# Sorting the tokens of a second MoE's first eight blocks on TensorE instead of through HBM

## The chip, the cores and the metric

One core of a Trainium2 chip runs the whole program. The metric is the device time of one execution in microseconds; three runs were timed before the change, and one more execution was profiled. TensorE multiplies, VectorE (DVE), ScalarE (ACT) and GpSimd (POOL) work on elements, SyncE (SP) issues most DMAs.

## What is computed

A gated cross-attention block with two layers, on 2 x 512 tokens of 128 features: attention and an MoE, then feature-map attention and a second MoE. Only the second MoE matters here. Each token goes to one of eight experts, the one with the largest router weight:

```python
def _L1_ffn_ref(x, Wr, br, W1, b1, W2, b2):
    route_logits = jnp.einsum('bsd,de->bse', x, Wr) + br
    selected_expert = jnp.argmax(jax.nn.softmax(route_logits, axis=-1), axis=-1)
    out = jnp.zeros_like(x)
    for e in range(num_experts):
        h = jax.nn.gelu(jnp.einsum('bsd,dh->bsh', x, W1[e]) + b1[e], approximate=False)
        y = jnp.einsum('bsh,hd->bsd', h, W2[e]) + b2[e]
        out = jnp.where((selected_expert == e)[..., None], y, out)
    return out
x = x + jnp.tanh(g_ffn[1]) * _L1_ffn_ref(_layernorm(x, axis=-1), ...)
```

## The kernel before, in words

The kernel is one hand-written program per engine; the order on each engine is the order of its code, and semaphores tie the engines together. Before the second MoE it computes both attentions and the first MoE, with 1,024 tokens as eight tiles of 128. The normalised tokens stand in `pay` (128 partitions, 8 tiles, 128 normalised features, 128 of the residual, one token number).

The second MoE sorts the tokens by expert so that it need compute only one expert a token. VectorE turns the router's weights into masks, TensorE counts them (L1727, L1730), and VectorE computes from the counts a slot for each token (`slots`, L1220; as integers `slots_i`, L1221). Slots are grouped in 15 blocks of 128, each block with one expert; VectorE computes the expert of each block (`bexp`, L1223 to L1227; as integers `bexp_i`, L1227), its table row for the bias (`oh8`) and the hidden biases (`b1s`, up to L1235). POOL scatters `pay` to a table in HBM, `sorted_tokens`, by slot: eight indirect DMAs of 128 rows (L1405), with one semaphore for the first four and one for the others.

TensorE waits for the block experts (`s_be`) and loads them into fifteen registers (`value_load`, L1733), waits for the first four scatters, issues nine products that only keep its clock up (`busy`), waits for the other four, issues six more, and then transposes the blocks' tokens four blocks at a time (`block_in`, L1740, into PSUM banks 6 and 7). SP loads the sorted rows back: first the normalised halves of all blocks in four loads (L919), then their residual halves with the token numbers in four more (L923). ScalarE copies each group of transposed tokens as 16-bit (`tokens_hi`), VectorE the rest (`tokens_lo`), since every product is made of 16-bit hi and lo parts.

Then TensorE runs the blocks: `block_hidden(b)` (12 products, L1749, two banks), and two blocks behind `block_output(b-2)` (L1758 and L1763, two banks). Between them ScalarE applies the gelu (L1555) and makes the hi copy (L1560), VectorE the lo copy (L1252). VectorE adds the residual (L1261, L1263), and POOL scatters the block's rows to the output (L1412). Before the change, groups 2 and 3 of the tokens are transposed in the first two turns of this loop, and VectorE makes the lo copies of groups 0, 1 and 2 ahead of it.

Of the kernel before, what the change touches and what calls it, by code (L numbers as in the profile page):

```python
# [25 lines left out]
P = 128  # L26
# [23 lines left out]
for _n, _w in (("bo", D), ("gq", HD), ("bq", HD), ("gk", HD), ("bk", HD), ("gx", 2), ("gf", 2),  # L50
               ("fmb", D), ("fcb", D), ("br", E1), ("iota", 8), ("k128", 8), ("before", 64), ("block", NB)):
    ROW[_n] = (_at, _at + _w)
    _at += _w
# [3 lines left out]
def build(nc, x_d, out_d, rows_d, ident_d, tri_d, ctx_d, wq_d, wk_d, wv_d, wo_d, cols_d, fmq_d, unused_d,  # L57
          wgate_d, wdown_d, wrouter_d, fcw_d, wr_d, w1_d, b1_d, w2_d, b2_d):
    with ExitStack() as ctx:
# [130 lines left out]

        xs_d = nc.dram_tensor("sorted_tokens", (NB * P, ROWW), F32, kind="Internal").ap()
# [52 lines left out]
        s_id = sem("token_ids")  # L244
        s_ii = sem("slot_ids")
# [642 lines left out]
        def _(sp):  # L888
# [28 lines left out]
            for q in range(4):  # L917
                b0, b1 = 4 * q, min(4 * q + 4, NB)
                sp.dma_start(xs_rows[:, b0:b1, 0:D], xs_d[b0 * P:b1 * P, 0:D].rearrange("(b p) d -> p b d", p=P))\  # L919
                  .then_inc(s_xl[q], 16)  # L920
            for q in range(4):
                b0, b1 = 4 * q, min(4 * q + 4, NB)
                sp.dma_start(xs_rows[:, b0:b1, D:ROWW], xs_d[b0 * P:b1 * P, D:ROWW].rearrange("(b p) d -> p b d", p=P))\  # L923
                  .then_inc(s_xr[q], 16)
# [9 lines left out]
        def _(dve):  # L934
# [266 lines left out]
            ln_scale(3, 1)  # L1201
            gates_dve(dve, 1, link)
# [19 lines left out]

            link(dve.tensor_tensor(boh[:], row("block").unsqueeze(2).to_broadcast([P, NB, E1]),  # L1223
# [4 lines left out]
            dve.tensor_scalar(oh8[:], bexp[0:E1, 1], cols[0:E1, 4:5], None, ALU.is_equal).then_inc(s_oh, 1)  # L1228
            link(dve.tensor_tensor(boh[:], row("iota").unsqueeze(1).to_broadcast([P, NB, E1]),
# [13 lines left out]
            for q in range(3):  # L1243
                tokens_lo(q)
            for b in range(NB + 2):
                if b == 1:
                    tokens_lo(3)
# [6 lines left out]
                if b >= 2:  # L1254
# [5 lines left out]
                    y = ps[:, 2 + b % 2, 0:2 * D].rearrange("p (v n) -> p v n", v=2)  # L1260
# [6 lines left out]
        def _(pool):  # L1267
# [130 lines left out]

            for e in range(E1):
# [20 lines left out]
        def _(act):  # L1420
# [115 lines left out]
            features_act(act, weights_hi, lambda: inverse(2, 1), lambda: inverse(3, 0))  # L1536
            ln_act(act, 3, 0)
            inverse(3, 1)
            ln_act(act, 3, 1)
# [10 lines left out]
            for b in range(NB):  # L1550
# [10 lines left out]
                if b < 2:  # L1561
                    tokens_hi(b + 2)

        @block.tensor
        def _(pe):
# [165 lines left out]
            last.then_inc(s_cum, 1)  # L1731
            pe.wait_ge(s_be, 1)
# [111 lines left out]
```

## Time and profile before

| | before |
|---|---|
| three runs, median (lowest, highest) | 362.14 us (361.57, 364.44) |
| the profiled execution | 361.61 us, of which 359.8 us span from the first to the last instruction |
| mean granted TensorE clock | 0.92 |
| busy: TensorE, weight loads, VectorE, ScalarE, POOL | 307.8, 159.0, 247.0, 182.4, 162.8 us |

In the rows below, times count from the span's start. "idle before" or the square brackets behind a row tell how long the engine had waited and what ended the wait; "issue" is time in which the engine waited for nothing that the profile shows. Register, branch and semaphore instructions are not shown as busy. PEclk is the granted clock as a share of 2.4 GHz.

### The profile page before, as it was taken

The page shows a single profiled execution, that of the slowest core. Times are in us where ns is not written, and L with a number is a line of the kernel's source. Part 1 is how long each engine was busy: PE and PEld are TensorE (multiplying, and loading weights), DVE is VectorE, ACT ScalarE, POOL GpSimd, SP SyncE. Part 2 cuts the span into 40 slices and gives each one's busy share as a digit, 9 for nine tenths or more (in the row PEclk, how much of TensorE's full clock was granted, in tenths as well). Part 3 has the DMA queues.
Part 4 walks back from the last instruction along what each step waited for, and adds up shares of the span by engine and source line. Part 5 has one row for each costly group of instructions (what it writes and reads, how often), then busy time and mean ns, then how long its engine had stood idle before and what let it go on. Part 6 is the DMA issues. An engine that isn't in the chain of part 4 may idle for free.

```text
span 359.8 us, 5963 instructions
## 1 busy us (share of the span) xinstructions
PE 307.8 (86%) x2000; PEld 159.0 (44%) x2000; DVE 247.0 (69%) x676; ACT 182.4 (51%) x368; POOL 162.8 (45%) x188
## 2 busy tenths in 40 slices
PE   0989899877999999999879999999999996068992
PEld 0334444443344444646744444433335264036881
DVE  5997979785677777437569899566667655214773
ACT  3255865943766666350169532554451611019990
POOL 4731954790977788866001100432231500710665
PEclk9989999955999999999988999999999996579996
DMA  7920000320000000300000000012223000262100
GB/s 229 311 62 0 0 3 0 114 76 3 1 2 2 0 3 2 117 2 4 0 0 2 1 2 1 2 59 64 60 74 104 0 2 0 88 182 69 32 28 5
DMA packets 13742, 15.35 MB, mean 43 GB/s; under 512 B 2944, under 2 KB 10123, under 8 KB 13584
## 3 DMA queue, kind: packets, MB, share of 16 engines
q1 hardware_dynamic: 12848, 13.38, 12.4%
q0 software_dynamic: 864, 1.58, 1.3%
q8 instruction: 17, 0.28, 0.3%
q14 instruction: 13, 0.11, 0.1%
HBM read 13.28 MB, written 4.01 MB: 48 GB/s over the span
## 4 chain that ended last, share of the span: by engine, by line
PE 43%; DVE 8%; POOL 6%; issue 6%; ACT 4%; DMA 1%; POOLq 0%; ACTq 0%; DVEq 0%
PE ps L1701 6%; PE ps L635 5%; POOL el L551 4%; PE ps L453 4%; PE ps L673 2%; PE ps L1749 2%; PE ps L647 2%; PE ps L668 2%; PE ps L1763 2%; DVE qT L763 2%; PE ps L678 2%; PE ps L656 2%; PE ps L622 2%; PE ps L351 2%; PE ps L446 1%
## 5 line engine op out<-in xcount | busy, mean ns | idle before, releaser
L551 POOL TENSOR_TENSOR el<-e,eh 128x512 f16<-128x512 f32 x40 | 45.5, 1158 | 21.4 <-ACT eh L541 20.6
L538 ACT ACTIVATE e<-ps 128x512 f32<-128x512 f32 x40 | 24.8, 619 | 29.3 <-PE ps L401 14.9
L763 DVE TENSOR_REDUCE qT<-ps 128x2 f32<-128x308 f32 x64 | 26.9, 469 | 17.6 <-PE ps L635 17.6
L1396 POOL TENSOR_TENSOR big<-stage,big 128x512 f16<-128x512 f32 x16 | 18.4, 1170 | 41.2 <-ACT big L1534 41.2
L563 DVE TENSOR_REDUCE mx<-ps 128x2 f16<-128x308 f32 x64 | 27.8, 480 | 8.8 <-PE ps L382 8.3
L635 PE MATMUL ps<-kT,big 64*128 64x308 f32 x128 | 27.8, 467 | 1.1 <-DVE qT L763 0.8
L1412 POOL DMA_INDIRECT out<-work,ids_i x15 | 16.7, 1111 | 24.9 <-DVE work L1263 17.7
L351 PE MATMUL ps<-ident 128*128 128x512 f16 x49 | 15.4, 459 | 14.1 <-issue 13.5
L1573 PE MATMUL ps<-stage,ctxT 128*128 128x512 f32 x48 | 23.9, 642 | 1.6 <-DVE work L1076 1.2
L541 ACT ACTIVATE eh<-ps 128x512 f16<-128x512 f32 x40 | 25.0, 624 | 0.0
L1701 PE MATMUL ps<-big,work 128*128 128x512 f16 x96 | 22.8, 394 | 2.4 <-DVE work L1123 2.4
L396 PE MATMUL ps<-qT,kT 128*128 128x512 f16 x64 | 20.1, 404 | 4.0 <-ACT eh L541 4.0
L635 PEld LDWEIGHTS ps<-kT,big 64*128 64x128 f32 x128 | 13.0, 184 | 22.8 <-DVE qT L763 15.6
L1313 POOL TENSOR_TENSOR big<-work,big 128x252 f16<-128x252 f32 x32 | 20.2, 661 | 4.3 <-ACT big L1476 4.3
L382 PE MATMUL ps<-kT,qT 128*128 128x154 f16 x128 | 17.0, 256 | 5.7 <-ACT qT L517 2.3
L1388 POOL TENSOR_TENSOR pay<-pay,work 128x128 f32<-128x128 f32 x7 | 3.0, 435 | 38.5 <-DVE work L1164 38.5
L733 ACT ACTIVATE big<-ps,fbias,cols 128x512 f32<-128x512 f32 x8 | 6.2, 778 | 23.5 <-PE ps L622 23.5
L1555 ACT ACTIVATE stage<-ps,b1s 128x128 f32<-128x128 f32 x60 | 17.0, 366 | 1.7 <-PE ps L1749 1.6
L1450 ACT ACTIVATE work<-ps 128x512 f32<-128x512 f32 x24 | 13.3, 589 | 8.1 <-PE ps L1573 8.0
L382 PEld LDWEIGHTS ps<-kT,qT 128*128 128x128 f16 x128 | 9.9, 104 | 16.8 <-ACT qT L517 5.9
L1405 POOL DMA_INDIRECT sorted_tokens<-pay,slots_i x8 | 7.9, 988 | 20.6 <-DVE slots_i L1221 18.5
L1573 PE MATMUL ps<-stage,el 128*128 128x512 f32 x32 | 16.8, 649 | 0.1
(267 smaller groups left out, 718.9 us busy)
## 6 DMA issues: line engine op xcount, KB each, us to landing
stage<-w_in SPq DMA_DIRECT2D x16, 256.0 KB, 2.9
sorted_tokens<-unused_in SPq DMA_DIRECT2D x1, 1927.5 KB, 12.8
stage<-wdown_in SPq DMA_DIRECT2D x1, 1024.0 KB, 5.0
work<-sorted_tokens SPq DMA_DIRECT2D x3, 258.0 KB, 5.0
work<-sorted_tokens SPq DMA_DIRECT2D x3, 256.0 KB, 3.3
stage<-wk_in SPq DMA_DIRECT2D x1, 512.0 KB, 3.3
pay<-x_in SPq DMA_DIRECT2D x1, 512.0 KB, 7.4
stage<-wv_in SPq DMA_DIRECT2D x1, 512.0 KB, 8.2
```

What stands on the lines that cost most here:

```text
L351: pe.matmul(ps[:, bank, :], ident16[:], ident16[:].unsqueeze(1).to_broadcast([P, N // P, P]), start=True, stop=True)
L382: last = pe.matmul(ps[:, half, u * M:u * M + M], qT[:, g % 3, j, t * P:t * P + P], kT[:, 0, b, h, 0:M], start=True, stop=True)
L396: last = pe.matmul(ps[:, s_bank(n), :], kT[:, w, b, h, 0:KA], qT[:, g % 3, slot, :], start=(w == 0), stop=(w == 1))
L538: act.activation(e32[:, slot, :], ps[:, s_bank(i), :], ACT.Exp).then_inc(s_e, 1)
L541: act.activation(eh[:, it % 2, slot, :], ps[:, s_bank(i), :], ACT.Exp).then_inc(s_eh, 1)
L551: pool.tensor_tensor(el[:, g % 2, slot, :], e32[:, slot, :], eh[:, g % 2, slot, :], ALU.subtract).then_inc(s_el, 1)
L563: dve.tensor_reduce(mx0[:, g % 2, 2 * half:2 * half + 2, j], ps[:, half, 0:2 * M].rearrange("p (u m) -> p u m", u=2), AX.X, ALU.max).then_ ...
L635: pe.matmul(ps[:, max_bank(TB * g + t, u), 0:2 * M], qT1[lo:hi, g, t * P:t * P + P], kb[lo:hi, g, 2 * u:2 * u + 2, 0:M], start=True, stop= ...
L763: dve.tensor_reduce(mx1[:, g % 2, t, 2 * u:2 * u + 2], ps[:, max_bank(TB * g + t, u), 0:2 * M].rearrange("p (j m) -> p j m", j=2), AX.X, A ...
L1313: last = pool.tensor_tensor(qs[:, t, h:h + G, 1, 0:HD - 1], qn[:, t % 2, h:h + G, 0:HD - 1], qs[:, t, h:h + G, 0, 0:HD - 1], ALU.subtract)
L1573: pe.matmul(pair(n)[:, half, :], x, w[:, half * 512:half * 512 + 512], start=True, stop=True)\
L1701: last = pe.matmul(ps[:, 2 * (t % 2) + u, :], hh0[:, c, a, t * P:(t + 1) * P], wds[:, w, c, u * 512:u * 512 + 512], start=(n == 0), stop=( ...
```

## The change

For blocks 0 to 7 the tokens that TensorE multiplies no longer come back from HBM. ScalarE and VectorE split `pay` into 16-bit hi and lo (`xt`). POOL makes the numbers 0 to 1,023 as 16-bit (`slot16`). For each tile and each group of four blocks VectorE compares the group's 512 numbers with the tile's slots (`picks_of`): a 128x512 table of zeros and ones. TensorE multiplies the token tile by the table and sums over the eight tiles, hi and lo (`picked`, 16 products of 128x512): what comes out is the group's tokens, sorted and transposed, in the PSUM bank where the transposes had put them. The scatter to HBM stays, for blocks 8 to 14 and for all residuals. Groups 2 and 3 are transposed in turns 4 and 5 of the block loop and their lo copies made in turns 6 and 7. SP's loads of the normalised halves of groups 0 and 1 are gone, and the others are ordered anew. `block_output` goes round four banks in place of two. The clock-keeping products ahead of the blocks are gone. The row of constants grows by 128 numbers (`place`).

```diff
+            for u in range(2):
+                dve.wait_ge(s_th, u + 1)
+                tiles = slice(TB * u, TB * u + TB)
+                dve.tensor_tensor(xt[:, 1, tiles], pay[:, tiles, 0:D], xt[:, 0, tiles], ALU.subtract).then_inc(s_tl, 1)
             gates_dve(dve, 1, link)
...
             dve.tensor_copy(slots_i[:], slots[:]).then_inc(s_sl, 1)
+            def picks_of(q):
+                for t in range(T):
+                    dve.tensor_scalar(picks[q][:, t, :], slot16[:, 512 * q:512 * q + 512], slots[:, t:t + 1], None,
+                                      ALU.is_equal).then_inc(s_pk, 1)
+
+            dve.wait_ge(s_si, 1)
+            picks_of(0)
...
             dve.tensor_copy(bexp_i[:], bexp[0:1, 1]).then_inc(s_be, 1)
             dve.tensor_scalar(oh8[:], bexp[0:E1, 1], cols[0:E1, 4:5], None, ALU.is_equal).then_inc(s_oh, 1)
+            picks_of(1)
...
-            for q in range(3):
-                tokens_lo(q)
+            tokens_lo(0)
+            tokens_lo(1)
             for b in range(NB + 2):
-                if b == 1:
-                    tokens_lo(3)
+                if b in (6, 7):
+                    tokens_lo(b - 4)
...
+            pool.tensor_tensor(slot16[:].rearrange("p (b r) -> p b r", b=8), row("k128").unsqueeze(2).to_broadcast([P, 8, P]),
+                               row("place").unsqueeze(1).to_broadcast([P, 8, P]), ALU.add).then_inc(s_si, 1)
             for e in range(E1):
                 weights_lo(e)
...
+            def tokens_split(u):
+                act.wait_ge(s_xn, T * 3 + TB * (u + 1))
+                tiles = slice(TB * u, TB * u + TB)
+                act.activation(xt[:, 0, tiles], pay[:, tiles, 0:D], ACT.Copy).then_inc(s_th, 1)
+
             ln_act(act, 3, 0)
+            act.wait_ge(s_u1, GT)
+            tokens_split(0)
             inverse(3, 1)
+            tokens_split(1)
             ln_act(act, 3, 1)
...
-                if b < 2:
-                    tokens_hi(b + 2)
+                if b in (4, 5):
+                    tokens_hi(b - 2)
...
+            def picked(q):
+                for t in range(T):
+                    pe.wait_ge(s_pk, T * q + t + 1)
+                    for v in range(2):
+                        last = pe.matmul(ps[:, 6 + q, :], xt[:, v, t, :], picks[q][:, t, :], start=(t == 0 and v == 0),
+                                         stop=(t == T - 1 and v == 1))
+                last.then_inc(s_bt, 1)
+
+            pe.wait_ge(s_tl, 2)
+            picked(0)
             pe.wait_ge(s_be, 1)
             expert = [pe.value_load(bexp_i[0:1, b:b + 1], min_val=0, max_val=E1 - 1) for b in range(NB)]
...
-                if b >= 2:
-                    pe.wait_ge(s_ye, b - 1)
+                if b >= 4:
+                    pe.wait_ge(s_ye, b - 3)
...
-            pe.wait_ge(s_sc[0], 16 * TB)
-            busy(pe, 0, 9)
-            pe.wait_ge(s_sc[1], 16 * TB)
-            busy(pe, 0, 6)
+            picked(1)
             pe.wait_ge(s_wl, 2 * E1)
             pe.wait_ge(s_oh, 1)
             pe.wait_ge(s_b2, 2)
-            block_in(0)
-            block_in(1)
             for b in range(NB + 2):
                 if b < NB:
                     if b % 4 == 0:
                         pe.wait_ge(s_bl, b // 4 + 1)
                     block_hidden(b)
-                if b < 2:
-                    block_in(b + 2)
+                if b in (4, 5):
+                    block_in(b - 2)
```

TensorE's instructions between the counting of the masks (L1730 before) and the first block's products, before the change. `TENSOR_LOAD bexp_i` and the two register instructions (ISA) behind it stand there fifteen times, once for each block; L351 are the clock-keeping products, L1740 the transposes of the first eight blocks.

```order
L1730 MATMUL ps<-maskb,onesb 128x8 x8
L1733 TENSOR_LOAD bexp_i
L1733 ISA x2
...
L351 MATMUL ps<-ident 128x512 x15
L1740 MATMUL ps<-ident,work 128x128 x8
L1749 ISA
L1749 MATMUL ps<-kT,big 128x128 x2
```

The same place after it (L1771 are the products with the tables; `el` and `work` hold the tables of the two groups, `eh` the split tokens):

```order
L1765 MATMUL ps<-maskb,onesb 128x8 x8
L1771 MATMUL ps<-el,eh 128x512 x16
L1778 TENSOR_LOAD bexp_i
L1778 ISA x2
...
L1771 MATMUL ps<-work,eh 128x512 x16
L1794 ISA
L1794 MATMUL ps<-kT,big 128x128 x2
```

The fillers and transposes have gone; the fifteen register loads now stand between the two groups of products.

VectorE's instructions from the slots (L1220) on, before:

```order
L1220 TENSOR_REDUCE slots<-gt 128x8
L1221 CAST slots_i<-slots 128x8
L1223 TENSOR_TENSOR boh<-rows,e 128x120
L1225 TENSOR_REDUCE bexp<-boh 128x15
L1226 TENSOR_SCALAR bexp<-bexp 128x15
L1227 CAST bexp_i<-bexp 1x15
L1228 TENSOR_SCALAR oh<-bexp,cols 8x15
L1229 TENSOR_TENSOR boh<-rows,bexp 128x120
```

And after:

```order
L1236 TENSOR_REDUCE slots<-gt 128x8
L1237 CAST slots_i<-slots 128x8
L1241 TENSOR_SCALAR el<-slot,slots 128x512 x8
L1247 TENSOR_TENSOR boh<-rows,e 128x120
L1249 TENSOR_REDUCE bexp<-boh 128x15
L1250 TENSOR_SCALAR bexp<-bexp 128x15
L1251 CAST bexp_i<-bexp 1x15
L1252 TENSOR_SCALAR oh<-bexp,cols 8x15
L1241 TENSOR_SCALAR work<-slot,slots 128x512 x8
L1254 TENSOR_TENSOR boh<-rows,bexp 128x120
```

The first eight tables stand ahead of the block experts, the other eight behind them.

SP's last DMAs, before (`work` holds the sorted rows; 128 columns are the normalised half, 129 the residual half with the token number):

```order
L913 DMA stage<-w_in 128x512
L914 DMA stage<-w_in 128x512
L919 DMA work<-sorted_tokens 128x4x128 x3
L919 DMA work<-sorted_tokens 128x3x128
L923 DMA work<-sorted_tokens 128x4x129 x3
L923 DMA work<-sorted_tokens 128x3x129
```

And after:

```order
L928 DMA work<-sorted_tokens 128x4x129
L928 DMA work<-sorted_tokens 128x4x128
L928 DMA work<-sorted_tokens 128x4x129
L928 DMA work<-sorted_tokens 128x3x128
L928 DMA work<-sorted_tokens 128x4x129
L928 DMA work<-sorted_tokens 128x3x129
```

Two of the eight loads have gone, and the first one is now a residual half.

## Rows read from the trace of the kernel before

**Rows 1.** Stretches: us; busy PE, PEld, DVE, ACT, POOL; PEclk, DMA share, GB/s

```profile
305.00:310.00 5.00, 0.00 (x0) 0.00 (x0) 3.41 (x14) 0.00 (x0) 3.27 (x4) 0.58 0.15 53
...
335.00:340.00 5.00, 5.00 (x61) 4.01 (x59) 3.63 (x10) 4.85 (x15) 3.18 (x4) 1.00 0.14 42
```

**Rows 2.** The chain of waits that ended last: start, us, what

```profile
305.35 0.18 DVE slots_i L1221
...
309.83 2.94 DMA sorted_tokens<-pay,slots_i
312.78 3.90 issue
316.68 4.76 PE ps L351 x15
...
323.38 1.13 PE ps L1749 x12
```

**Rows 3.** Timeline of VectorE: start, us, line, operation, out<-in

```profile
306.26 0.16 DVE L1227 CAST bexp_i<-bexp 1x15 uint32<-1x15 f32 x1
306.34 0.22 DVE L1228 TENSOR_SCALAR oh<-bexp,cols 8x15 f16<-8x15 f32 x1
```

**Rows 4.** DMA queues from 306 to 317 us (all of them): packets, MB, share

```profile
q0 software_dynamic: 384, 1.05, 27.0%
```

**Rows 5.** Groups of VectorE's instructions by line and form: busy us, mean ns

```profile
L1252 DVE TENSOR_TENSOR kT<-stage,kT 128x512 f16<-128x512 f32 x15 | 10.4, 691 | 5.2 <-ACT kT L1560 5.2
...
L519 DVE COPY qT<-ps 128x1024 f16<-128x1024 f16 x8 | 5.5, 691 | 4.5 <-PE ps L418 3.7
...
L1217 DVE TENSOR_SCALAR e<-e 128x8 f32<-128x8 f32 x1 | 0.2, 164 | 0.0
```

**Rows 6.** Stretches of one us: us, PE busy (x), PEclk, DMA share, GB/s

```profile
316.00:317.00 1.00, 0.32 (x1) 0.50 0.37 132
...
319.00:320.00 1.00, 1.00 (x5) 0.77 0.88 243
```

**Rows 7.** Timeline of TensorE's weight loads: one ahead of a clock-keeping product

```profile
317.50 0.15 PEld L351 LDWEIGHTS ps<-ident 128*128 128x128 f16 x1 [0.28 <-issue]
```

**Rows 8.** Timeline of TensorE, ScalarE and VectorE in the first blocks

```profile
324.40 0.63 PE L1740 MATMUL ps<-ident,work 128*128 128x128 f32 x4
...
324.87 0.91 PE L1749 MATMUL ps<-kT,big 128*128 128x128 f16 x12
...
325.77 0.63 ACT L1560 ACTIVATE kT<-stage 128x512 f16<-128x512 f32 x1
...
326.92 0.69 DVE L1240 TENSOR_TENSOR kT<-ps,kT 128x512 f16<-128x512 f32 x1 [3.08 <-ACT kT L1545]
327.52 0.68 DVE L1252 TENSOR_TENSOR kT<-stage,kT 128x512 f16<-128x512 f32 x1
...
328.26 0.28 PE L1758 MATMUL ps<-b2hl,oh 8*128 8x256 f16 x1 [1.22 <-DVE kT L1252]
```

**Rows 9.** Of the page: GB/s in 40 slices; a DMA of the start, KB, us

```profile
GB/s 229 311 62 0 0 3 0 114 76 3 1 2 2 0 3 2 117 2 4 0 0 2 1 2 1 2 59 64 60 74 104 0 2 0 88 182 69 32 28 5
...
rows<-rows_in SPq DMA_DIRECT2D x1, 373.5 KB, 5.6
```

**Rows 10.** Timeline of POOL, TensorE, ScalarE and VectorE ahead of the slots

```profile
232.62 2.27 POOL L1396 TENSOR_TENSOR big<-stage,big 128x512 f16<-128x512 f32 x2 [4.87 <-ACT big L1534]
...
295.88 1.06 PE L351 MATMUL ps<-ident 128*128 128x512 f16 x2
296.13 0.60 ACT L813 ACTIVATE e<-ps 128x512 f32<-128x512 f32 x1 [2.31 <-PE ps L805]
...
298.75 0.23 DVE L844 TENSOR_TENSOR gt<-ps,rows 128x64 f32<-128x64 f32 x1 [3.19 <-PE ps L826]
```

**Rows 11.** SP's loads of the residual halves (L923): issue times, time to landing

```profile
L923 SPq DMA_DIRECT2D work<-sorted_tokens x4: 487/507/1357, 319.8 to 321.4; - x4
...
DMA to landing us min/median/max: 4.7/5.2/5.5
```

More of the change, by code:

```diff
@@ L50 @@
 for _n, _w in (("bo", D), ("gq", HD), ("bq", HD), ("gk", HD), ("bk", HD), ("gx", 2), ("gf", 2),
-               ("fmb", D), ("fcb", D), ("br", E1), ("iota", 8), ("k128", 8), ("before", 64), ("block", NB)):
+               ("fmb", D), ("fcb", D), ("br", E1), ("iota", 8), ("k128", 8), ("before", 64), ("block", NB), ("place", P)):
     ROW[_n] = (_at, _at + _w)
@@ L189, in build @@
         b1s = sb("b1s", [P, NB, HC1])
+        slot16 = sb("slot16", [P, 2 * 512], F16)
+        xt = eh_flat[:, 0:T * D].bitcast(F16).rearrange("p (v t d) -> p v t d", v=2, t=T)
+        picks = tuple(f.bitcast(F16).rearrange("p (t n) -> p t n", t=T)
+                      for f in (el[:].rearrange("p z a b -> p (z a b)").bitcast(F32)[:, 0:T * 256], work[:, 6144:8192]))
         xs_d = nc.dram_tensor("sorted_tokens", (NB * P, ROWW), F32, kind="Internal").ap()
@@ L244, in build @@
         s_id = sem("token_ids")
+        s_si = sem("slot_numbers")
+        s_th = sem("tokens_hi")
+        s_tl = sem("tokens_lo")
+        s_pk = sem("tokens_picked")
         s_ii = sem("slot_ids")
@@ L916, in _, with load @@
             sp.wait_ge(s_sc[1], 16 * TB)
-            for q in range(4):
+            def load(q, lo, hi, landed):
                 b0, b1 = 4 * q, min(4 * q + 4, NB)
[L919 to L924, printed above, removed]
+                sp.dma_start(xs_rows[:, b0:b1, lo:hi], xs_d[b0 * P:b1 * P, lo:hi].rearrange("(b p) d -> p b d", p=P))\
+                  .then_inc(landed[q], 16)
+            load(0, D, ROWW, s_xr)
+            load(2, 0, D, s_xl)
+            load(1, D, ROWW, s_xr)
+            load(3, 0, D, s_xl)
+            load(2, D, ROWW, s_xr)
+            load(3, D, ROWW, s_xr)
             sp.wait_ge(s_fin, 16 * NB)
@@ L1754, in block_output @@
                 pe.wait_ge(s_h1l, b + 1)
-                if b >= 2:
-                    pe.wait_ge(s_ye, b - 1)
-                y = ps[:, 2 + b % 2, 0:2 * D].rearrange("p (v n) -> p v n", v=2)
-                pe.matmul(ps[:, 2 + b % 2, 0:2 * D], oh8[:, b:b + 1].to_broadcast([E1, P]),
+                if b >= 4:
+                    pe.wait_ge(s_ye, b - 3)
+                y = ps[:, 2 + b % 4, 0:2 * D].rearrange("p (v n) -> p v n", v=2)
+                pe.matmul(ps[:, 2 + b % 4, 0:2 * D], oh8[:, b:b + 1].to_broadcast([E1, P]),
                           b2hl[:].rearrange("e v n -> e (v n)"), start=True, stop=False)
@@ L1797, in laid_out @@
                     ("br", f["L1_ffn_br"]), ("iota", np.arange(8)), ("k128", P * np.arange(8)),
-                    ("before", np.tril(np.ones((8, 8)), -1).reshape(-1)), ("block", np.arange(NB))):
+                    ("before", np.tril(np.ones((8, 8)), -1).reshape(-1)), ("block", np.arange(NB)), ("place", np.arange(P))):
         row[0, ROW[name][0]:ROW[name][1]] = v
```

2 lines of the change are left out of this document (1 added, 1 removed).

## The prediction

> **What bounds the kernel now.** I read the profile in four steps. First the busy time by stretch of the last 60 us: the block loop at 335 to 340 us keeps TensorE busy 5.00 of 5.00 us, but from 305 to 310 us TensorE does nothing and VectorE 3.4 us [rows 1]. So what can be won lies between the slot numbers (ready at 305.35 + 0.18 = 305.53) and the first product of the first block at 323.38 [rows 2]: 17.9 us in which tokens go to HBM by scatter and come back sorted. Second, the chain of waits through that hole: four scatters, the last of them landed at 309.83 + 2.94 = 312.77, then 3.90 us of "issue", then 15 clock-keeping products for 4.76 us, then transposes, the hi and lo copies and the first block [rows 2].
>
> The third look is at those 3.90 us, on which everything below rests. TensorE's program waits there only for the scatters, which had landed. What else stands in its program at that place: fifteen register loads (one per block, L1733, each followed by two register instructions), behind a wait for the block experts. Those were written at 306.26 + 0.16 = 306.42 [rows 3]. From 306.42 to 316.68 are 10.26 us, 0.684 us for each of the fifteen. Register instructions are not shown as busy, so "issue" is how they would look. The other cause that I could think of, instructions fetched late, has no row: between 306 and 317 us the only queue that moved anything is POOL's [rows 4]. I take it that the loads bind there, hidden until 312.8 us behind the scatters and visible for the last 3.9 us.
>
> The Trainium skill (DMA: Bandwidth & Descriptors, section Latency and other measured facts) puts the floor of a `tensor_load` at about 600 ns. By that figure fifteen would take an estimated 9.0 us, 1.3 us less than by the rows, and the sum below would come out at 361.0; the trace's 0.684 us is not far above the page's floor.
>
> Fourth, what the first blocks of the loop wait for [rows 8], and the start of the kernel [rows 9].
>
> **What changes, and its price.** The scatter no longer feeds blocks 0 to 7. Their sorted, transposed tokens come from two groups of 16 products, each 128x512, with tables that VectorE makes. But the fifteen register loads stay on TensorE's instruction stream, now between the first group and the second, still behind the block experts; and VectorE computes these after the first eight tables. So the new path to block 0 is: first eight tables, block experts, fifteen loads, second group, block 0.
>
> *Tables.* Eight 128x512 comparisons, 16-bit in and out. No row shows one. From below: 164 ns for a tensor-scalar on 8 elements, nearly all fixed. From above: 691 ns for 512 elements at one element a step. The nearest by type is a 16-bit copy, 1,024 elements in 691 ns [rows 5]: less the fixed 0.155 us, 0.52 ns an element, so 0.155 + 0.27 = 0.42 us. Where no wait stands between them, an instruction starts some 0.08 us before the last one ends (306.34 against 306.42 [rows 3]). So 0.34 us each, 2.7 us for eight; ends 0.7 us (0.08 each) and 4.9 us (0.61 each). I take 2.7.
>
> The skill (VectorE: DVE Perf Modes, section The perf-mode tier table) lets a tensor-scalar on 16-bit data in SBUF run four elements a cycle. By its 693 ns for 2,048 elements I estimate 0.29 us for 512 and 1.6 us for eight tables; the sum would be 361.2.
>
> *Loads.* The block experts come at 306.42 + 2.7 = 309.1 and the loads end at 309.1 + 10.26 = 319.4. The first group of products (from about 306.0, when the first table is made) is queued before and runs beside them, about 5 us, so it costs nothing here; the cover is some 8 us.
>
> *Second group.* TensorE has then idled from about 311 to 319.4. In the row of 305 to 310 us, with no product, the mean granted clock is 0.58 [rows 1], and the clock is at 0.50, its 1.2 GHz level, when products start at 316.68; it rises within 319 to 320 us [rows 2, 6]. The 15 clock-keeping products have the same 128x512 size and the same cold start and took 4.76 us [rows 2]; the sixteenth adds some 0.2, half of the 0.15 + 0.28 = 0.43 us from one weight load to the next at the half clock [rows 7]. So 5.0 us: to 324.4. Bounds: 16 at 0.21, 3.4 us, if the clock is up; 16 at 0.43, 6.9 us, if it stays down. Block 0 starts some 0.1 later, at 324.5, against 323.38 before: **+1.1 us**.
>
> So the clock-keeping products, the transposes and the wait for the scatter are gone from the path (323.38 - 316.68 = 6.70 us), and tables and second group (2.7 + 5.0 + 0.1 = 7.8) stand in their place.
>
> *The loop.* The first block's hi activations were there at 325.77 + 0.63 = 326.40, but VectorE copied the third group's lo tokens first (326.92), so the lo activations began at 327.52, 1.1 us late, and TensorE idled 1.22 us before the first output [rows 8]. After, the activations go first, and the first outputs are not held by two banks: I count those 1.1 and, an estimate, 0.3: -1.4. Against it, the seven transposes of blocks 8 to 14 filled that idle time before; now they stand in blocks 4 and 5, where TensorE is packed. The four took TensorE from 324.40 to the next product at 324.87, 0.47 us [rows 8], the other three in proportion 0.35: +0.8. Together **-0.6** (ends -1.4 and +0.8).
>
> *The start.* The row constants grow by 128 columns, 373.5 to 437.5 KB, on a load for which the kernel's first instructions wait. At the 229 to 311 GB/s of the first slices [rows 9] that is **+0.25 us** (0 if it is absorbed).
>
> *At nothing.* POOL's slot table of 128x1024 costs about what its next two additions of 128x512 cost, 2.27 us, and falls in the 4.87 us of idle ahead of them; VectorE's two subtractions (0.69 each [rows 5]) fall in 3.19 us of idle; ScalarE's second split (about 0.6) may push L813 from 296.13 by 0.1 to 0.2, and TensorE's fillers run to 295.88 + 1.06 = 296.94 while L813 ended at 296.73 [rows 10]. Uncovered, these would be 2.3, 1.4 and 0.2 us. SP's loads now go residuals 0, tokens 2, residuals 1, tokens 3, then the rest. Behind tokens 2 TensorE queues the third output and sixth hidden product, from about 332; before, the last of all eight loads was issued at 321.4 and landed by 326.9 [rows 11]. Cover 5 us, whatever the scatters lose beside the new tables.
>
> **Sum:** +1.1 - 0.6 + 0.25 = +0.7 us on the profiled execution's 361.61, **362.3 us**. The median of the three runs is 362.14 (361.57 to 364.44), so this is no change that can be told.
>
> **Rivals.**
> 1. *The loads are not what took 3.90 us, or run free beside products.* Then VectorE sets the start: from 305.4 its 3.4 us of this stretch [rows 1], 5.4 of tables for both groups and 0.8 for the lo copy end at 315.0; block 0 starts some 8.4 us sooner: 361.6 - 8.4 - 0.6 + 0.25 = 352.9. For it: no row names the loads. Against it: the wait that stands there was over at 312.77, and nothing else fills the gap [rows 2, 4].
> 2. *The tables run at one element a step:* 4.9 in place of 2.7, 364.5, slower than before by 0.8%. It decides above 1% of the time before from (3.6 - 0.7) / 8 = 0.36 more a table, 0.70 us. Against: 16-bit data.
> 3. *The register loads wait until the queued products have run* (about 311, not 309.1): +2, 364.2, slower than before too. If the loads start later than 309.4 or so, this side is decided. The trace has no load behind a product.
> 4. *Tables nearly free, or the clock still high:* 1.1 to 2.1 us less, 360.2 to 361.2. For it: a type that VectorE copies at twice the step rate may go faster still; against it: the clock was down after each long hole.
>
> **How the numbers follow.** About 1% (3.6 us) is what a measurement of this kernel tells from no change. Chances: the forecast with its own spread (361.2 to 363.5) 45 in 100; rival 4, 19; rival 3, 12; rival 2, 8; rival 1, 14; the remaining 2, several of 2, 3 and a slow clock together. Range 359.8 to 365.5: it leaves out rival 1 and the stacked costs, and takes in nearly all of each unknown's bounds taken singly. Faster by over 1%: rival 1 and a little of 4, 0.15. Slower by over 1% (above 365.8): part of 2, 3 and the stack, 0.07. Same: 0.78.
>
> **What would show it.** Right: on TensorE a hole of some 8 us of "issue" between the two groups of 16 products, ending some 10.3 us after the block experts; the second group beginning at the half clock; block 0 within 2 us of 323.4; the first output without its 1.2 us wait. Wrong: a second group that follows the first within a microsecond or two (rival 1), tables above 0.6 us (rival 2), a hole that begins only at the end of the first group and still lasts 10 us (rival 3), or block loops that wait for SP's loads.

## The result, and the profile after

The changed kernel's median is 360.89 us (359.19 to 365.06, twenty runs), that of the kernel before beside it 362.32 us: a ratio of 0.9951 [0.9933, 0.9968], 1.2 to 2.4 us less. Ratios, here and below, leave out the few executions that ran in the chip's slower state, and need not be the quotient of the two medians. The time lies within the range and within 1%, but on the other side of no change than the forecast of 362.3 us, which was a little slower than before. The profiled executions took 361.61 and 360.36 us.

The chain of waits of the changed kernel (start, us, what), where [rows 2] stood:

```profile
304.36 0.17 DVE slots_i L1237
304.53 2.17 DVE el L1241 x8
...
309.86 8.15 issue
318.02 5.22 PE ps L1771 x16
323.24 0.69 PE ps L1794 x12
...
324.00 1.15 ACT stage L1590 x4
325.15 0.02 issue
325.18 0.63 ACT kT L1595
```

The path is the one that the prediction drew: tables, 8 us of "issue", a second group of sixteen products, block 0. VectorE's timeline has the sizes [rows 3]:

```profile
304.44 2.27 DVE L1241 TENSOR_SCALAR el<-slot,slots 128x512 f16<-128x512 f16 x8
...
307.46 0.16 DVE L1251 CAST bexp_i<-bexp 1x15 uint32<-1x15 f32 x1
307.54 0.22 DVE L1252 TENSOR_SCALAR oh<-bexp,cols 8x15 f16<-8x15 f32 x1
307.68 2.17 DVE L1241 TENSOR_SCALAR work<-slot,slots 128x512 f16<-128x512 f16 x8
```

and TensorE's has the hole and the first blocks [rows 8]:

```profile
304.93 4.93 PE L1771 MATMUL ps<-el,eh 128*128 128x512 f16 x16 [2.76 <-DVE el L1241]
318.02 5.22 PE L1771 MATMUL ps<-work,eh 128*128 128x512 f16 x16 [8.16 <-issue]
323.07 1.50 PE L1794 MATMUL ps<-kT,big 128*128 128x128 f16 x24
325.28 1.13 PE L1794 MATMUL ps<-kT,big 128*128 128x128 f16 x12 [0.71 <-ACT stage L1590]
326.59 0.28 PE L1803 MATMUL ps<-b2hl,oh 8*128 8x256 f16 x1 [0.17 <-DVE kT L1277]
```

Eight tables take 2.27 us. From the block experts (307.46 + 0.16 = 307.62) to the second group are 10.40 us, 0.69 for each register load. The second group takes 5.22 us, beginning at the half clock. TensorE waits 0.17 us before the first output where it waited 1.22.

By stretch, 305 to 310 us is now filled with tables and the first group (TensorE's hole comes behind it), and the loop is as packed as before [rows 1] (us; busy PE, PEld, DVE, ACT, POOL; PEclk, DMA share, GB/s):

```profile
305.00:310.00 5.00, 4.86 (x16) 1.71 (x16) 4.90 (x21) 0.10 (x1) 4.39 (x3) 0.74 0.15 54
335.00:340.00 5.00, 5.00 (x61) 3.90 (x59) 4.73 (x12) 4.90 (x16) 3.15 (x3) 1.00 0.08 26
```

VectorE went from 3.63 to 4.73 us of 5 there, its idle time used up by the lo copies of blocks 8 to 14, made ahead of the loop or in its second turn before.

### The profile page after: what moved, and what is told of

Its sections match the earlier page's. It is cut to its first block, busy times and chain, and to the rows that moved or that the text cites. A ratio compares the mean times of both kernels' runs of the same rounds, so it can differ in the third digit from the quotient of the medians.

```text
span 358.5 us, 6000 instructions
## 1 busy us (share of the span) xinstructions
PE 309.1 (86%) x2009; PEld 158.1 (44%) x2009; DVE 252.0 (70%) x694; ACT 183.1 (51%) x370; POOL 166.6 (46%) x189
## 4 chain that ended last, share of the span: by engine, by line
PE 38%; DVE 9%; issue 8%; ACT 8%; POOL 5%; POOLq 0%; ACTq 0%; DVEq 0%
PE ps L1736 6%; PE ps L644 5%; ACT stage L1590 5%; POOL el L560 4%; PE ps L462 4%; PE ps L682 2%; PE ps L656 2%; PE ps L677 2%; DVE qT L772 2%; PE ps L687 2%; PE ps L665 2%; PE ps L631 2%; PE ps L1771 1%; PE ps L455 1%; PE ps L452 1%
## 5 line engine op out<-in xcount | busy, mean ns | idle before, releaser
L772 DVE TENSOR_REDUCE qT<-ps 128x2 f32<-128x308 f32 x64 | 26.9, 469 | 17.6 <-PE ps L644 17.6
L1608 PE MATMUL ps<-stage,ctxT 128*128 128x512 f32 x48 | 24.7, 662 | 1.4 <-DVE work L1088 1.2
L1432 POOL DMA_INDIRECT sorted_tokens<-pay,slots_i x8 | 10.2, 1280 | 20.6 <-DVE slots_i L1237 18.5
L391 PEld LDWEIGHTS ps<-kT,qT 128*128 128x128 f16 x128 | 9.9, 104 | 17.6 <-ACT qT L526 5.9
L1608 PE MATMUL ps<-stage,el 128*128 128x512 f32 x32 | 15.7, 612 | 0.2 <-DVE vc L1106 0.2
L1608 PEld LDWEIGHTS ps<-stage,ctxT 128*128 128x128 f32 x48 | 9.7, 211 | 14.0 <-issue 9.1
## 6 DMA issues: line engine op xcount, KB each, us to landing
sorted_tokens<-unused_in SPq DMA_DIRECT2D x1, 1927.5 KB, 13.5
```

The lines of the kernel that those rows point to most:

```text
L391: last = pe.matmul(ps[:, half, u * M:u * M + M], qT[:, g % 3, j, t * P:t * P + P], kT[:, 0, b, h, 0:M], start=True, stop=True)
L772: dve.tensor_reduce(mx1[:, g % 2, t, 2 * u:2 * u + 2], ps[:, max_bank(TB * g + t, u), 0:2 * M].rearrange("p (j m) -> p j m", j=2), AX.X, A ...
L1608: pe.matmul(pair(n)[:, half, :], x, w[:, half * 512:half * 512 + 512], start=True, stop=True)\
```

## The experiments

Times named below as "block 0" count from the start of `slots_i` to the first hidden product; "the loop" counts from that product to the start of the last output scatter (33.06 us before, 32.07 after).

### Are the register loads what the hole is made of?

First the fifteen loads were only moved: three ahead of the second group, five behind it, one behind each hidden product.

```diff
-            expert = [pe.value_load(bexp_i[0:1, b:b + 1], min_val=0, max_val=E1 - 1) for b in range(NB)]
+            load_experts(3)
...
             picked(1)
+            load_experts(5)
...
                     block_hidden(b)
+                    load_experts(1)
```

> The changed kernel, with the fifteen register loads apart: three ahead of the second group of products, five behind it, one behind each of the hidden products of the next blocks. Nothing else moves. Theory (the 8.16 us of issue between the two groups are these loads): the second group follows the tables, the hole of 8.16 us shrinks below 1 us, and the first block starts 8 to 9.6 us sooner relative to the slots; but tokens 2 and residuals 0 then come too late (tokens 2 landed at about 324.3 in the changed kernel, wanted at about 321.5), which gives back some 3 us: 354 to 356. Rival (the hole is something else, such as the clock, the products' end or a late fetch): the hole stays and the time is that of the changed kernel, 360 to 362.

354.76 us, 0.9817 [0.9775, 0.9859]. In its chain of waits the second group follows the first, at the full clock, and block 0 begins 9.46 us after the slot numbers in place of 18.71.

```profile
310.55 3.62 PE ps L1771 x16
314.33 1.25 PE ps L1800 x12
```

So the loads are the hole. The loop grew to 35.23 us: part of the gain was given back. The clock may have a part in that, as it is at 0.50 in this loop from 319 to 322 us. The same spreading in the kernel before (four ahead of the fillers, four behind them, one behind each hidden product) shows the part of the loads:

> The kernel before, with the fifteen register loads apart: four where they were, four behind the clock-keeping products, the others behind the hidden products. Theory (there they were hidden behind the scatters up to 312.8 and after that mostly behind the loads from HBM, which land at about 321): the clock-keeping products start at about 313 in place of 316.7, but the first block only 0 to 0.5 us sooner: 361.8 to 362.3. Rival (the 3.90 us lie on the path in full): 358.4.

362.41 us, 1.0016 [0.9987, 1.0045], a little above the range expected. With a load behind each hidden product TensorE stands idle some 0.5 us ahead of the output behind it; the profile puts that down to VectorE's lo copy. The loop is 35.40 us in place of 33.06. The kernel before with one row load and none in the loop (below), with the clock at 0.50 from 323 to 326 us as here, has a loop of 33.48: 1.9 us of the 35.40 are the seven loads'. Its timeline:

```profile
330.44 0.28 PE L1764 MATMUL ps<-b2hl,oh 8*128 8x256 f16 x1 [0.44 <-DVE kT L1252]
...
332.88 0.27 PE L1764 MATMUL ps<-b2hl,oh 8*128 8x256 f16 x1 [0.55 <-DVE kT L1252]
```

At its start the spread kernel gained only some 0.4 us on the profile of before: block 0 at 17.62, with the transposes now waiting for tokens from memory:

```profile
320.74 1.42 PE L1746 MATMUL ps<-ident,work 128*128 128x128 f32 x8 [1.62 <-DMA work<-sorted_tokens]
```

One load of the whole row, in place of fifteen loads, leaves none in the loop. In the changed kernel:

```diff
-            expert = [pe.value_load(bexp_i[0:1, b:b + 1], min_val=0, max_val=E1 - 1) for b in range(NB)]
+            expert = nc.values_load_multi_w_load_instructions(bexp_i[0:1, 0:NB], engines=[pe.engine], min_val=0, max_val=E1 - 1)[1]
```

> The changed kernel with one register load of all fifteen block experts in place of fifteen loads of one; nothing else differs. If a load costs its 0.69 us for each trip to memory and a row of fifteen needs few trips, the registers are there by about 309 us, before the second eight tables end (309.85 in the changed kernel). Then the second group follows the first as it did with the loads spread, block 0 begins 9.3 to 9.6 us after the slot numbers (18.7 in the changed kernel), and the loop has no load in it: 24.6 us from the first gelu to the last, plus up to 1.3 for a lower clock that now falls into the loop, plus up to 2 if TensorE waits behind the fifth hidden product for tokens 2, which land some 20 us after the slot numbers in the changed kernel. Time 352.5 to 355.5. If each of the fifteen values is read by itself, whatever the instruction, nothing changes: 360.9.

356.40 us, 0.9866 [0.9824, 0.9908], above the range expected. The hole shrank from 8.16 to 3.89 us, but did not close: 6.4 us from the block experts (307.71 + 0.16 = 307.87) to the second group. The loop is 32.07 us, as in the changed kernel, and TensorE waited for no tokens in it. In its timeline:

```profile
314.25 5.31 PE L1771 MATMUL ps<-work,eh 128*128 128x512 f16 x16 [3.89 <-issue]
```

The same row without the instructions that test each value's bounds (two a value):

```diff
-... min_val=0, max_val=E1 - 1)[1]
+... min_val=0, max_val=E1 - 1, skip_runtime_bounds_check_because='...')[1]
```

> The run with one row of fifteen, without the two register instructions that check each value's bounds (the values are held to their range by the minimum ahead of them; thirty instructions less). If these make up most of the 6.4 us from the block experts to the second group, the registers are there within 1 to 3 us and the second group follows the tables: block 0 at 9.5 to 11 us after the slot numbers, 351.5 to 353.5. If each value's read is what takes 0.43 us, it stays at 14.8 us and 356.4; in between, the share of each can be read from the hole.

The hole closed: the second group began at 311.00, at the end of the first, and block 0 at 9.07 us. But the time is 356.14 us, 0.9837 [0.9799, 0.9875], above the 351.5 to 353.5 expected and no better than with the checks, though two of the six executions took 353.7 and 353.9. In the profiled one (356.11) the loop is 36.44 us, 4.37 more than in the changed kernel. Most of that is a wait: TensorE now comes to the transposes of blocks 8 to 11 before their tokens are back from memory (waits of TensorE: us in total, times, longest):

```profile
PE ps L1785 <- DMA work<-sorted_tokens: 3.4, 1, 3.4
```

Behind the wait, from 326 to 330 us, the mean granted clock is 0.57; in the changed kernel it is 1.00 from 322 us to the end of the loop.

Between the two, a row of four ahead of the second group and eleven behind it:

```diff
+            load_experts(4)
...
             picked(1)
+            load_experts(NB - 4)
```

> The changed kernel with the block experts loaded as two rows: four values ahead of the second group, eleven behind it, beside its products. By the run with one row of fifteen (6.4 us from the block experts to the first product that followed, 0.43 a value) the four take 1.7 us and are there when the second eight tables end; the second group follows the first at the high clock, 3.6 us as with the loads spread, and the eleven (4.7 us) end about 1 us after it. Block 0 begins 10 to 10.8 us after the slot numbers (14.78 with one row, 18.71 in the changed kernel), the loop has no load in it, 24.6 to 26 us from the first gelu to the last: 352 to 353.5. If a load waits for the products queued ahead of it, block 0 begins at 13 or later and the time is 355 or more.

353.17 us, 0.9784 [0.9745, 0.9823]: the best of these versions, 7.8 us under the kernel before beside it (361.19 x 0.0216). Block 0 at 10.38 us, the loop 32.85 us, of which 0.9 is a wait for the same tokens.

The transposes of blocks 8 to 14 two turns later, on top of the run with one checked row:

```diff
-                if b in (4, 5):
-                    block_in(b - 2)
+                if b in (6, 7):
+                    block_in(b - 4)
```

> The run with one load, and the transposes of blocks 8 to 14 two turns later (turns 6 and 7; lo copies in VectorE's turns 7 and 9). If the tokens loaded from memory (20 us after the slot numbers) hold the loop at turn 4 once block 0 begins early, this gives back that wait: 0.5 to 2 us below the run with one load, 352 to 353.5. If nothing waits for them there, it is the same as that run within 0.5 us, or slower where the hidden product of block 8 then waits for its lo copy.

356.77 us, 0.9857 [0.9833, 0.9882], so no gain over 356.40, and not the 352 to 353.5 that a wait for tokens would have given back: with checked loads nothing waited for the tokens at turn 4, and now the hidden product of block 8 waits 1.1 us for its lo copy:

```profile
PE ps L1794 <- DVE kT L1265: 1.1, 1, 1.1
```

### What the removed piece was worth

With one row load, or with no clock-keeping products, the kernel before shows what stands behind each of them.

> The kernel before with one register load in place of fifteen. The prediction took 3.90 us of its hole for the visible part of the loads: by that block 0 starts up to 3.9 us earlier, 358.4. The look at the kernel before with its loads spread speaks for another: its transposes waited for the sorted tokens to land in memory until some 0.5 us before the place where the loads had let them go, so the loads hide a round trip that ends nearly with them. By that block 0 gains 0.4 to 0.7 us and the loop, without loads in it, keeps its length: 361.5 to 362.0. If the loop then still grows by 2 us as it did with the loads spread, it was not the loads in it but the clock or the later tokens: 363 to 364.

360.75 us, 0.9979 [0.9954, 1.0003], not told from no change, and a little below the range expected; block 0 at 17.79 us, the loop 33.48. TensorE's timeline: the fillers now run early, and TensorE waits for scatters and tokens.

```profile
312.89 3.53 PE L351 MATMUL ps<-ident 128*128 128x512 f16 x9 [9.66 <-DMA sorted_tokens<-pay,slots_i]
317.94 1.47 PE L351 MATMUL ps<-ident 128*128 128x512 f16 x6 [1.52 <-DMA sorted_tokens<-pay,slots_i]
321.08 0.63 PE L1740 MATMUL ps<-ident,work 128*128 128x128 f32 x4 [1.67 <-DMA work<-sorted_tokens]
```

```diff
             pe.wait_ge(s_sc[0], 16 * TB)
-            busy(pe, 0, 9)
             pe.wait_ge(s_sc[1], 16 * TB)
-            busy(pe, 0, 6)
```

> The kernel before without its fifteen clock-keeping products (a wait for the scatters stays). The prediction counted their removal as 4.76 us off the path. If what stands behind them is the landing of the sorted tokens in memory, which in the run with one register load came some 15.6 us after the slot numbers, then TensorE waits for it instead, the transposes and the first hidden products run at the half clock (some 1 us longer in all), and block 0 begins 17.5 to 18.8 us after the slot numbers: 361 to 362.5, no gain beyond 1 us. If the products alone set the start, block 0 begins 3 to 5 us earlier, and the time is 357 to 359.

360.39 us, 0.9978 [0.9954, 1.0002], not told from no change either; block 0 at 18.06 us, again set by the tokens:

```profile
318.73 1.94 PE L1740 MATMUL ps<-ident,work 128*128 128x128 f32 x8 [17.65 <-DMA work<-sorted_tokens]
```

So in the kernel before, two paths ran to block 0: the trip through memory, 17.6 to 18.1 us after the slot numbers, and the loads with the fillers behind them. Which of them ended last, and by how much, the repeats tell. The kernel before, three more times, and the changed one twice more:

> The kernel before once more, for a second profiled execution. In the pair of profiles at hand the changed kernel had its slot numbers 1.0 us earlier, and that is most of the 1.25 us between them. If that is where this execution's clock phases fell (the other runs put the slot numbers at 303.97 to 305.42 us, kernels with the change and without mixed), this one lies anywhere in that stretch, with block 0 17.7 to 18.3 us behind the slot numbers and 25.2 to 25.5 us from the first gelu to the last. If the change itself makes the stages ahead of it shorter, it lies at 305.2 to 305.5. Time 361.9 to 362.4.

361.91 us, 1.0021 [0.9996, 1.0046], as a kernel against itself should. But block 0 came at 19.33 us, not at the 17.7 to 18.3 expected.

> The changed kernel once more. Slot numbers anywhere from 304.0 to 305.4 if the 1.0 us ahead of them was the execution's own, within 304.2 to 304.6 if it belongs to the change; block 0 18.6 to 18.8 us behind them, 24.5 to 24.6 us from the first gelu to the last, so that the stages the change touches come to +0.7 and -0.6 to -1.0 against the kernel before again. Time 360.6 to 361.2.

360.26 us, 0.9974 [0.9952, 0.9996].

> The kernel before a third time, one look. The clock-keeping products took 4.76 us in the execution that the prediction rests on, 6.06 in the second one and 6.15 in the run with four banks; the two longer ones began at 314.64 and 315.31 us, the shorter one at 316.68. If their length hangs on where the clock comes up, not on the kernel, this execution again gives 4.7 to 6.2, longer the earlier they begin, and the first block begins at 322.6 to 323.4 us from the span's start whatever the slot numbers' time. If 4.76 is the rule, block 0 begins 18.0 us after the slot numbers.

> The kernel before a fourth time, one look; the same expectation as for the third.

> The changed kernel a third time, one look: second group 5.2 to 5.5 us, block 0 18.6 to 19.0 us after the slot numbers and at 322.5 to 323.2 us from the span's start; 24.55 us from the first gelu to the last.

363.87, 362.66 and 359.44 us, one execution each. The fillers were not longer the earlier they began, as was expected: the third execution's began at 317.45, last of all, and took 6.19 us. Start of `slots_i`, length of the products ahead of block 0 (fifteen fillers before, the sixteen of the second group after), block 0 and the loop, from the timelines, in us:

| execution | `slots_i` at | products | block 0 | loop |
|---|---|---|---|---|
| before, of the prediction | 305.35 | 4.76 | 18.03 | 33.06 |
| before, second | 303.31 | 6.06 | 19.33 | 33.14 |
| before, third | 306.11 | 6.19 | 19.46 | 33.12 |
| before, fourth | 304.87 | 6.31 | 19.59 | 33.02 |
| after, first | 304.36 | 5.22 | 18.71 | 32.07 |
| after, second | 303.64 | 5.49 | 18.95 | 32.08 |
| after, third | 303.40 | 5.35 | 18.84 | 32.08 |

The chain of the third execution of before, and TensorE's stretches in it (us, PE busy, PEclk, DMA share, GB/s):

```profile
313.34 4.11 issue
317.45 6.19 PE ps L351 x15
```

```profile
319.00:320.00 1.00, 1.00 (x4) 0.50 0.28 48
...
322.00:323.00 1.00, 1.00 (x4) 0.50 1.10 285
323.00:324.00 1.00, 1.00 (x8) 0.94 1.15 293
```

In the execution that the prediction read, the clock rose at 319 to 320 us, about 3 us after the fillers began at 316.68 [rows 6]. In this one it rose at 323, some 5.6 us after they began at 317.45. So 4.76 us was the exception among the four. Two more kernels here have the same fifteen fillers behind the same loads, the one with four output banks (chain of waits) and the one with tables that nobody reads (timeline), both below:

```profile
315.31 6.15 PE ps L351 x15
```

```profile
316.51 4.70 PE L356 MATMUL ps<-ident 128*128 128x512 f16 x15 [13.49 <-issue]
```

So two of six were short. What decides between the two lengths no run shows.

The slot numbers come at 303.3 to 306.1 us in the eight profiles without the change's preparations (mean 304.7), and at 303.4 to 305.4 in the ten with them (mean 304.5), so the 1.0 us by which they came earlier in the first pair of profiles (305.35 and 304.36) need not be the change's.

### What the loop's part is made of

The changed kernel with two output banks in place of four:

```diff
-                if b >= 4:
-                    pe.wait_ge(s_ye, b - 3)
-                y = ps[:, 2 + b % 4, 0:2 * D]...
+                if b >= 2:
+                    pe.wait_ge(s_ye, b - 1)
+                y = ps[:, 2 + b % 2, 0:2 * D]...
```

> The changed kernel with block_output on two banks again. Theory (the loop's gain of 1.2 us comes with the banks, since outputs no longer wait for the sums of two blocks before): 0.7 to 1.2 us slower than the changed kernel, 361.6 to 362.1, and waits of 0.6 to 0.7 us on the sums come back at the last outputs. Rival (the gain is from the moved lo copies alone): as the changed kernel, 360.9.

360.77 us, 0.9967 [0.9935, 0.9999], not the 361.6 to 362.1 expected. The loop is 32.53 us, 0.46 longer than with four, by a wait that the changed kernel does not have in its loop (waits of TensorE):

```profile
PE ps L1803 <- DVE work L1288: 1.7, 3, 0.7
```

And the kernel before with four:

> The kernel before with block_output on four banks, nothing else. Theory (banks alone shorten the loop a little, since its start is set by the lo copies of the tokens that stand ahead of the first block's): 0.3 to 0.7 us faster than before, 361.6 to 362.0. Rival (banks are the whole gain of the change): 1.4 us faster, 360.9.

361.18 us, 0.9965 [0.9938, 0.9991]; its loop is 32.60 us, 0.46 shorter, and the same wait (1.6 us in three before) is gone. The banks are worth 0.46 us of the loop in either kernel. The medians can't tell so little: by them the banks would be the whole gain in the kernel before and nothing in the changed one.

### The preparations alone

The kernel before with all that the change prepares (row constants, `slot16`, the split, sixteen tables, here all behind the block experts), and none of its products: the tables are not read.

```diff
             dve.tensor_scalar(oh8[:], bexp[0:E1, 1], cols[0:E1, 4:5], None, ALU.is_equal).then_inc(s_oh, 1)
+            dve.wait_ge(s_si, 1)
+            for q in range(2):
+                for t in range(T):
+                    last = dve.tensor_scalar(picks[:, t, :], slot16[:, 512 * q:512 * q + 512], slots[:, t:t + 1], None,
+                                             ALU.is_equal)
```

> The kernel before with the preparations of the change but not its products: 128 more columns of row constants, the table of slot numbers on GpSimd, the split of the tokens on ScalarE and VectorE, and sixteen tables on VectorE, all of them behind the block experts; nobody reads the tables, blocks 0 to 7 still come through memory. In the changed kernel one scatter took 3.23 us in place of 0.96 while VectorE made eight tables. If tables hold a scatter until they end, the second or third scatter ends here about 1 us after the sixteenth table, the last one 3.3 to 3.7 us later than in the kernel before, and with it the loads, the first block and the end: 365.3 to 366.2. If the long scatter had another cause, and the preparations are hidden: 362.1 to 362.6, with at most the 0.25 us that the prediction gave to the start.

362.19 us, 1.0003 [0.9981, 1.0025]. One scatter is long here too, the first (POOL's timeline), and the last of the eight begins 2 us later after the slot numbers than before (11.49 against 9.54):

```profile
305.67 2.97 POOL L1423 DMA_INDIRECT sorted_tokens<-pay,slots_i  x1 [18.47 <-DVE slots_i L1230]
308.94 1.05 POOL L1423 DMA_INDIRECT sorted_tokens<-pay,slots_i  x1 [0.30 <-issue]
```

The tokens from memory come later by as much: block 0 at 19.57 us, with a wait of 1.43 us for them. That is where the loads and fillers put it in three of four executions of the kernel before (19.33 to 19.59), which fits medians that agree. So the time is the one that was expected without a hold, but not for that reason: the scatters are held beside tables, by 2 us and not 3.5, and the other path hides it.

## Why the prediction was wrong

**What held.** The third look: the fifteen loads bind. 10.40 us was measured for 10.26. Moved, they let block 0 come 9.25 us sooner (18.71 to 9.46): the hole of 8.16 us is gone, and the second group, at the full clock, takes 3.62 us in place of 5.22. The first group of products runs beside them. The Trainium skill (DMA: Bandwidth & Descriptors, section Latency and other measured facts) has a floor of about 600 ns a load; at 0.69 us a load the trace lies above it, and agrees. The second group began at the half clock and took 5.22 to 5.49 us for the 5.0. *Tables* were 2.27 us for the 2.7, 0.4 less, and the estimate from the Trainium skill's page (VectorE: DVE Perf Modes, section The perf-mode tier table), 1.6 us, was 0.7 too low (its own terms, eight of 0.29 less 0.08, give 1.7). Nothing of what was costed at nothing shows as a wait, the scatters' delay neither: the last one began 11.88 us after the slot numbers where it had 9.54, and the cover of the loads from memory took it. The signs that the prediction named came, block 0 at 323.07 us among them; none of them measured the piece that was taken away.

**The step that failed** is the price of the piece removed ahead of block 0: "the clock-keeping products, the transposes and the wait for the scatter are gone from the path (323.38 - 316.68 = 6.70 us)". Its first term, 4.76 us, was read from one execution, and its length hangs on when the clock rises. In the three other executions of the same kernel it was 6.06 to 6.31 us, so that 8.0 to 8.3 us go off the path, not 6.70, for some 7.5 of tables and second group (2.3 + 5.2; block 0 begins 5.05 to 5.32 us after the group does). The prediction had the bounds of that clock in hand for the piece it added (3.4 to 6.9 us) and gave none to the piece it took away. Block 0 comes at 18.83 us on the mean of three executions after, against 19.10 of four before: -0.3 in place of **+1.1** (-0.15 if a third of the executions are short, as two of the six were). Against the one execution that the prediction read, 18.03, it comes 0.7 later: there the sum was near, and the sample was not.

**Sizes that were off.** *The loop:* -1.0 (the mean of 33.09 to that of 32.08) for **-0.6**, and not by the terms of the sum. The banks' 0.46 us stands for the 0.3. The first output's wait went as told (1.22 to 0.17), but it was not worth its 1.1, and the transposes did not cost their 0.8: both were priced on TensorE, and here ScalarE sets the pace. Its copies of the hi activations (L1560 before, L1595 after) follow each other in 1.69 us, the four gelu instructions of a block between them, all through the loop after the change and in its first blocks before it; they take longer there only where a hi copy of the tokens of blocks 8 to 14 (L1545, L1580) stands between them. ScalarE's timeline before, where the wait of 1.22 us ended at 328.26 and left no gap on it:

```profile
325.77 0.63 ACT L1560 ACTIVATE kT<-stage 128x512 f16<-128x512 f32 x1
326.31 0.58 ACT L1545 ACTIVATE kT<-ps 128x512 f16<-128x512 f32 x1
...
327.95 0.63 ACT L1560 ACTIVATE kT<-stage 128x512 f16<-128x512 f32 x1
328.49 0.47 ACT L1545 ACTIVATE kT<-ps 128x384 f16<-128x384 f32 x1
...
330.02 0.63 ACT L1560 ACTIVATE kT<-stage 128x512 f16<-128x512 f32 x1
```

and after:

```profile
325.18 0.63 ACT L1595 ACTIVATE kT<-stage 128x512 f16<-128x512 f32 x1
...
326.87 0.63 ACT L1595 ACTIVATE kT<-stage 128x512 f16<-128x512 f32 x1
...
331.94 0.63 ACT L1595 ACTIVATE kT<-stage 128x512 f16<-128x512 f32 x1
332.48 0.58 ACT L1580 ACTIVATE kT<-ps 128x512 f16<-128x512 f32 x1
...
334.12 0.63 ACT L1595 ACTIVATE kT<-stage 128x512 f16<-128x512 f32 x1
334.65 0.47 ACT L1580 ACTIVATE kT<-ps 128x384 f16<-128x384 f32 x1
...
336.19 0.63 ACT L1595 ACTIVATE kT<-stage 128x512 f16<-128x512 f32 x1
```

The steps are 2.18 and 2.07 us around the two token copies in either kernel, so moving them cost ScalarE nothing. The kernel before with four banks still has the first wait, 1.24 us, and a loop of 32.60: beside the banks, all that the change does to the loop is worth 0.53 us. Some 0.3 of that lies ahead of the first gelu, which began 1.22 us after the first hidden product (324.60 and 323.38) and now begins 0.93 after it (324.00 and 323.07); the rest no run parts. *The start:* nothing for **+0.25**. The load of the row constants took 5.6 to 6.0 us with 373.5 KB [rows 9], over four executions, and 5.6 to 5.9 with 437.5 KB, over three. VectorE's first instruction on them began at 6.81 to 7.21 us before and at 6.82 to 7.08 after. In the first profile after:

```profile
rows<-rows_in SPq DMA_DIRECT2D x1, 437.5 KB, 5.6
```

**The sum by measured terms:** -0.3 at block 0, -1.0 in the loop, 0 at the start: -1.3 us for +0.7 (-1.15 by two short of six). The two comparisons measured -1.2 to -2.4 and -0.1 to -1.7 us (0.9974 [0.9952, 0.9996]). It leaves nothing that needs another cause, though differences under a microsecond in the stages ahead of the slot numbers could not be told: those move by up to 3 us from one execution to the next.

**The rivals.** The first (loads free) is refuted by 10.40 us of hole, and the time that it gave, 352.9, is what the kernel reaches where most of the loads lie beside products: 353.17. The second and third (slow tables, loads waiting for queued products) did not come. The time of the fourth, 360.2 to 361.2, is the one that came, but not its mechanism: the tables were not nearly free and the clock was low. That a removed piece could be worth more than the row showed was no rival at all.

**What the change left on the table.** In the kernel before, the loads lay beside the trip through memory, by which alone block 0 would begin 1.0 to 1.5 us sooner than the mean of 19.10: taking the loads or the fillers away alone moved it to 17.6 to 18.1 us, and the time by no more than can be told. The change took the trip through memory off the path of the first eight blocks and left the loads on it. Only both together give the 7 to 8 us.

## What to carry to other kernels

A stretch that began at a low clock had no single length here (4.70 to 6.31 us for the same fifteen products): before pricing the removal of such a stretch, read it in several executions, and give what is taken away the same two bounds as what is put in. Where a hole has two causes that end nearly together, an edit of one of them shows nothing; look for what ends second, and for how much later it would have to be to count. Before pricing an engine's wait, look at whether the engine that sets the pace stops for it: TensorE's 1.22 us did not stop ScalarE here. Load registers as a row, ahead of the place that needs them and beside work that doesn't.

## What the runs showed of the hardware

- The granted clock rose about 3 us after TensorE began again in one execution of the kernel before, and about 5.6 us after in another, with the same instructions and the same 13.5 us of idle ahead. Fifteen products of 128x512 took 4.70 to 6.31 us for that, over six executions.
- One register load takes 0.69 us with the two instructions that test its bounds. A row of fifteen took 6.4 us with thirty such instructions. Without them the row was there by 311.00, when the second group began in step with the end of the first, at most 2.4 us after the block experts (308.48 + 0.16 = 308.64): the tests are 4 us or more of the 6.4, at least 0.13 us each. The shorter hole bought no time in the median here, since the memory's tokens were next (3.4 us of wait).
- One scatter of 0.96 us took 3.23 us beside tables, in all the profiles of the changed kernel:

```profile
306.38 0.96 POOL L1432 DMA_INDIRECT sorted_tokens<-pay,slots_i  x1 [0.30 <-issue]
307.65 3.23 POOL L1432 DMA_INDIRECT sorted_tokens<-pay,slots_i  x1 [0.30 <-issue]
311.19 0.96 POOL L1432 DMA_INDIRECT sorted_tokens<-pay,slots_i  x1 [0.30 <-issue]
```

It ended 1.03 us after the second eight tables (307.68 + 2.17 = 309.85). The Trainium skill (SBUF — State Buffer, section SBUF: two separate sides) has VectorE's faster modes lock GpSimd out of a shared pair of ports, so that it can't write the descriptors of its DMAs. The long scatter agrees; that the first scatter took only 1.25 us beside the first eight tables, and two later ones 1.05 and 0.96 beside the sixteen of the run with tables alone, does not, so the mechanism stays open. That the tables have to do with it is borne out by the kernel before, without them, where none of the eight took more than 1.16 us.
